# A decoder layer: the normed rows of the second layer norm on ScalarE, the gated context planes on GpSimd

### What is the reference?

```python
def _layernorm(x, eps=1e-05):
    m = jnp.mean(x, axis=-1, keepdims=True)
    v = jnp.var(x, axis=-1, keepdims=True)
    return (x - m) / jnp.sqrt(v + eps)

def kan_linear(x, base_w, spline_w, spline_scaler):
    base = jax.nn.silu(x2) @ base_w.T
    bases = b_splines(x2, make_grid(in_f))          # 8 planes
    ...
    return base + spline

x = x + self_attention(_layernorm(x), ...)
x = x + cross_attention(_layernorm(x), ctx_1024, ctx_1024, ...)   # this norm is "norm2"
x = x + ffn(_layernorm(x), ...)
```

### What does the change do?

Step 9 of norm2 leaves VectorE. VectorE computes instead one more 128x1 column, the shift -(mean * r2), and ScalarE makes the normed rows as scale * x + bias from two columns. The base planes of the context go from VectorE to GpSimd, as two operations each, (tanh + 1) * 0.5 and then times ctx. The factor 0.5 is thereby in the plane, and GpSimd no longer halves the summed base weight. GpSimd does tile 0 after the base sum, and tile 1 after four of the eight scaled planes of the x weights. The other operations stay in their order.

```diff
+            def dve_shift(self, dve, t):
+                v = self.v[t]
+                dve.wait_ge(self.step[t], 9)
+                nc.vector.tensor_scalar(v[:, 15:16], v[:, 6:7], v[:, 14:15], -1.0, ALU.mult, ALU.mult).then_inc(self.step[t], 1)
+
+            def act_normed(self, act, t):
+                v = self.v[t]
+                act.wait_ge(self.step[t], 10)
+                nc.scalar.activation(self.xn[t][:], x[:, t], ACT.Identity, bias=v[:, 15:16], scale=v[:, 14:15]).then_inc(self.normed.sem, 1)
...
 # GpSimd
-                nc.gpsimd.tensor_tensor(base[:, 1], base[:, 1], base[:, 2], ALU.add).then_inc(base_summed, 1)
-                pool.wait_ge(base_summed, 1)
-                nc.gpsimd.tensor_scalar(kan_w(1, NB), base[:, 1], 0.5, None, ALU.mult).then_inc(kan_w_ready[1], 1)
-                for c in PLANE_ORDER:
+                nc.gpsimd.tensor_tensor(base[:, 1], base[:, 1], base[:, 2], ALU.add).then_inc(kan_w_ready[1], 1)
+                def gate_ctx(t):
+                    await_(pool, ctx_kan.tanh_out, t)
+                    plane = ctx_kan.planes[t][:, NB]
+                    nc.gpsimd.tensor_scalar(plane, plane, 1.0, 0.5, ALU.add, ALU.mult).then_inc(gate_halved, 1)
+                    pool.wait_ge(gate_halved, t + 1)
+                    nc.gpsimd.tensor_tensor(plane, plane, ctx_t[:, t * P:(t + 1) * P], ALU.mult).then_inc(ctx_kan.silu.sem, 1)
+                gate_ctx(0)
+                for n, c in enumerate(PLANE_ORDER):
+                    if n == 4:
+                        gate_ctx(1)
                     scale(0, c, kan_w(0, c), kan_w_ready[0])
...
 # ScalarE
                 ctx_kan.act_fold(act, 1, 0)
+                norm2.act_normed(act, 0)
                 norm2.act(act, 0)
...
                 x_kan.act_tanh(act, 0)
+                norm2.act_normed(act, 1)
                 norm2.act(act, 1)
...
 # VectorE
-                norm2.dve(dve, [0])
-                ctx_kan.dve_silu(dve, 0)
+                for n in range(9):
+                    norm2.dve_step(dve, 0, n)
+                norm2.dve_shift(dve, 0)
                 self_att.dve_divide(dve, 1)
...
-                norm2.dve(dve, [1])
-                ctx_kan.dve_silu(dve, 1)
+                for n in range(9):
+                    norm2.dve_step(dve, 1, n)
+                norm2.dve_shift(dve, 1)
```

More of the change, by code:

```diff
@@ L167, in build @@
         ctx_v_scaled = sem("ctx_v_scaled")
-        base_summed = sem("base_summed")
+        gate_halved = sem("gate_halved")
         kan_w_ready = [sem(f"kan_w_ready{n}") for n in range(2)]
@@ L194, in __init__ @@
                 self.bank_of = bank_of
-                self.v = [sb(f"{name}_v{t}", [P, 15]) for t in range(NT)]
+                self.v = [sb(f"{name}_v{t}", [P, 16]) for t in range(NT)]
                 self.xn = [sb(f"{name}_xn{t}", [P, D]) for t in range(NT)]
```

### Where does the old version spend its time?

How to read it: one execution, slowest core, us unless ns; L and a number is a source line. 1 busy time by engine, 2 the same in 40 slices (tenths; PEclk the granted TensorE clock), 3 DMA queues, 4 the chain that set the end, 5 groups by cost and what they waited for, 6 DMA issues and landing times.

```text
span 114.1 us, 2517 instructions; the slowest of 8 cores (110.6 to 114.1 us)
## 1 busy us (share of the span) xinstructions
PE 100.8 (88%) x883; PEld 78.4 (69%) x883; DVE 78.0 (68%) x251; ACT 67.4 (59%) x169; POOL 43.2 (38%) x58
## 2 busy tenths in 40 slices
PE   5999999999993798749999999789999899896891
PEld 2355767677892798649999987457777655664680
DVE  1907878938686149898690448498797687899721
ACT  5018996676864679419600003977698998992210
POOL 7140989999999999990000000000000000000000
PEclk9999999999999589985999999999999999999999
DMA  3899999999930000000000000000000000000001
GB/s 79 163 246 294 300 338 311 328 315 323 330 128 0 0 6 0 0 0 0 0 6 0 0 0 0 0 0 6 0 9 0 0 3 0 6 0 0 0 0 46
DMA packets 3180, 9.23 MB, mean 81 GB/s; under 512 B 352, under 2 KB 1632, under 8 KB 3168
## 3 DMA queue, kind: packets, MB, share of 16 engines
q1 hardware_dynamic: 3168, 9.08, 26.3%
HBM read 8.94 MB, written 0.13 MB: 80 GB/s over the span
## 4 chain that ended last, share of the span: by engine, by line
PE 62%; DVE 19%; ACT 12%; issue 4%; ACTq 0%; DVEq 0%
PE bank L938 11%; PE bank L334 9%; PE bank L943 7%; PE bank L183 7%; PE bank L452 7%; PE bank L420 6%; DVE norm_xn L230 4%; PE bank L363 3%; PE bank L987 3%; ACT exps L323 2%; PE bank L375 2%; ACT ctx_kan_u L504 2%; DVE ctx_kan_planes L548 1%; ACT ctx_kan_u L498 1%; ACT probs L344 1%
## 5 line engine op out<-in xcount | busy, mean ns | idle before, releaser
L732 POOL TENSOR_TENSOR spl<-spl,scaler 128x384 f32<-128x384 f32 x24 | 23.4, 1008 | 3.3 <-DMA spl<-in_spline 3.3
L334 PE MATMUL bank<-consts,exps 128*128 128x128 f32 x112 | 16.3, 278 | 1.1 <-ACT exps L323 0.8
L323 ACT ACTIVATE exps<-bank,cross_row_max 128x256 f32<-128x256 f32 x32 | 13.4, 482 | 5.1 <-DVE cross_row_max L463 5.0
L334 PEld LDWEIGHTS bank<-consts,exps 128*128 128x128 f32 x112 | 12.4, 141 | 4.6 <-ACT exps L323 3.2
L463 DVE CUSTOM_DVE_ANT_0 bank<-bank,mask_q 128x256 f32<-128x256 f32 x32 | 12.6, 455 | 3.1 <-PE bank L452 3.1
L348 DVE COPY probs<-bank 128x512 f32<-128x512 f32 x15 | 10.3, 688 | 5.8 <-PE bank L334 4.9
L323 ACT ACTIVATE exps<-bank,self_row_max 128x128 f32<-128x128 f32 (+1 forms) x32 | 11.2, 453 | 1.9 <-DVE self_row_max L430 1.9
L938 PE MATMUL bank<-ctx_kan_planes,spl 128*128 128x128 f32 x64 | 9.5, 296 | 0.4 <-issue 0.4
L183 PE MATMUL bank<-idle_in 128*128 128x512 bf16 x26 | 8.7, 498 | 1.2 <-DVE idle_in L1142 1.2
L344 ACT ACTIVATE probs<-bank 128x512 f32<-128x512 f32 x13 | 7.8, 599 | 2.7 <-PE bank L334 2.5
L938 PEld LDWEIGHTS bank<-ctx_kan_planes,spl 128*128 128x128 f32 x64 | 8.6, 209 | 0.7 <-issue 0.7
(11 more groups left out here) (135 smaller groups left out, 203.7 us busy)
## 6 DMA issues: line engine op xcount, KB each, us to landing
spl<-in_spline SPq DMA_DIRECT2D x6, 768.0 KB, 12.4
out_w<-in_out_w SPq DMA_DIRECT2D x1, 640.0 KB, 20.6
scaler<-in_scaler SPq DMA_DIRECT2D x3, 192.0 KB, 9.0
base<-in_base SPq DMA_DIRECT2D x1, 576.0 KB, 14.1
rope_c<-in_rope SPq DMA_DIRECT2D x1, 576.0 KB, 19.3
ffn_i<-in_ffn SPq DMA_DIRECT2D x1, 576.0 KB, 21.3
uniform<-in_uniform SPq DMA_DIRECT2D x1, 256.0 KB, 8.2
mask_q<-in_mask_q SPq DMA_DIRECT2D x1, 256.0 KB, 19.7
```

The costliest lines, as they stand in the source:

```text
L323: last = nc.scalar.activation(exps[u % len(exps)][:, g * w:(g + 1) * w], bank[:, g * w:(g + 1) * w], ACT.Exp, bias=self.row_max[t][:, h:h ...
L334: last = nc.tensor.transpose(banks[self.turn_bank[u]][:, b * P:(b + 1) * P], exps[u % len(exps)][:, b * P:(b + 1) * P], ident)
L732: nc.gpsimd.tensor_tensor(dst, kan_w(r, c), scaler[:, r], ALU.mult).then_inc(done, 1)
```

### How long did it take before?

| what | us |
| --- | --- |
| measured, median of 3 (lowest to highest) | 115.4 (115.3 to 116.66) |
| the profiled execution, its time | 115.89 |
| its span on core 5, the slowest and the one profiled (mean granted clock 0.970) | 114.1 |
| span of cores 0, 1, 2, 6 (clock 0.970 to 0.984) | 113.3, 113.5, 113.2, 113.7 |
| span of cores 3, 4, 7 (clock 1.000) | 110.9, 110.6, 110.7 |
| busy on core 5: TensorE, VectorE, ScalarE, GpSimd | 100.8, 78.0, 67.4, 43.2 |

### Did it help?

New time over old: 0.971, so faster.

The kernel takes 112.33 us (median of four, 112.31 to 116.34), and the kernel before, in the same comparison, 115.74 us (115.3 to 116.66). The ratio is 0.971, 95% interval 0.963 to 0.979: faster by 2.9%. The execution of 116.34 us, in which two cores ran at a mean clock of 0.88, is left out of the ratio.

What follows compares the result with a forecast made beforehand. The prediction took one VectorE instruction at both norms, held up by GpSimd, to bound the kernel. Tile gains of 0.9 and 2.1 us sum to 3.0; with 0.5 for the clock, 115.4 - 3.0 - 0.5 = 111.9 us, range 110.3 to 113.3.

Steps and rivals of the forecast that it cites:

- the 2 us of the normed rows: At both norms, one VectorE instruction takes 2.08 us (tile 0) and 2.03 us (tile 1), read as held up by GpSimd.
- a gain of 0.9 us: Tile 0: ScalarE makes the rows by 35.05, so the transposition starts near 35.1 instead of 35.97.
- a gain of 2.1 us: Tile 1: the context plane leaves the queue behind the norm, and the transposition moves up by 2.1 us.
- the gated plane waited because it stood behind the norm: Tile 1: the rows hold up the gated context plane queued behind them on VectorE; TensorE idles 2.28 us for it.
- the clock 0.5 us on the slowest core: After the two idle stretches the clock falls to 0.50; shorter idle time gives back perhaps 0.5 us on the slowest core.
- the cores with full clock 1.9 us: Cores with full clock gain less, some 1.9 us, but do not set the time.
- several us of slack: GpSimd's list grows by less than 1 us net and has several us of slack before the products of x.

### Why was the prediction right, and which of its steps missed?

The main cause of the measured 3.4 us (115.74 to 112.33) is that VectorE no longer runs instructions that GpSimd holds up at the two places where TensorE waits for VectorE. The normed rows of a tile take 0.34 us on VectorE with GpSimd at rest, and took 1.6 to 2.9 us in tile 0 on all cores and 2.0 to 2.2 us in tile 1 on five of eight. Two runs show it with the rows left on VectorE. With VectorE's list untouched and GpSimd made to wait for the rows of tile 1, they took 0.34 to 0.35 us on all cores and the kernel 114.37 instead of 116.31 us. With the gates (the products (tanh + 1) * ctx that make the base planes of the context) on GpSimd and the rows left on VectorE, but with one of their two tensor operands in PSUM, they took 0.35 us beside a busy GpSimd, and the kernel 110.03 instead of 116.52 us. The same two-tensor form with both operands in SBUF, and the gates left on VectorE, gave 115.97 us instead of 116.31, with holds of up to 2.5 us.

The Trainium skill, "SBUF — State Buffer", section "Who interferes with whom", says that a VectorE instruction with two SBUF inputs, or in a mode that uses both ports, contends with GpSimd, and one with at most one SBUF input outside those modes does not. The run with the operand in PSUM agrees: 0.35 us. The page also says that whoever issues first has the port pair for its whole instruction, and the other one is blocked. Here the two differ from the page, and the measurement decides: the wait was longer than one GpSimd instruction, up to 3.4 us over several that followed each other without a gap, of about 1.0 us (or 0.44 us) each; and gates with two SBUF inputs that came in the middle of GpSimd's work took 0.28 us on some cores, as if alone.

Point by point:

- The prediction read the 2 us of the normed rows as VectorE held up by GpSimd, from the end of the rows within 0.1 us of the end of GpSimd's run. Right: with GpSimd paused there, the rows took 0.34 us.
- It gave tile 0 a gain of 0.9 us, with the rows as a fifth ScalarE operation of 0.32 us. Measured 0.80 us on the slowest cores (2.18 to 1.38 us from the last statistic to the transposition). ScalarE's operation with a column for scale and a column for bias took 0.48 us and not 0.32 us. The 0.32 us was a quarter of a row of four that overlap (1.27 us); each of the four takes 0.39 us by itself.
- It gave tile 1 a gain of 2.1 us, as neither the rows nor the gate waits on VectorE any more. Measured 2.04 us (2.87 to 0.83 us).
- It said that the gated plane waited because it stood behind the norm. So it did in the kernel before, but the step missed that the gate is itself held, though that cost nothing in the sum. With only the rows moved to ScalarE the gate, 0.28 us when it is not held, took 2.67 us on core 0, and the kernel took 115.64 us (111.59 to 115.77). The gate reads two tensors from SBUF and is held just as the rows are, so the rows could not be moved alone.
- It gave the clock 0.5 us on the slowest core and treated it as a separate term. The size is about right: the slowest core's span fell from 114.1 to 110.5 us, 3.6 us, of which the two waits are 2.8; the clock's second fall (0.50 from 52 to 54 us on core 5) is gone. The tie between the two was missed. In the kernel before, the five cores whose clock fell behind tile 0 (0.50 to 0.52 from 38 to 40 us) came to the rows of tile 1 more than 1 us behind the start of GpSimd's run of eight, and all five were held; the three others came 0.1 us behind it and were not. With the clock kept up by idle matmuls in the kernel before, six of eight cores escaped the hold and spanned 110.1 to 111.0 us; two did not, and the kernel still took 115.9 us (113.41 to 117.07).
- It gave the cores with full clock 1.9 us and said that they do not set the time. Cores 3, 4 and 7 went from 110.9, 110.6 and 110.7 to 108.5, 108.4 and 109.1 us, 1.6 to 2.4 us each.
- It gave GpSimd several us of slack. Right: GpSimd's busy time went from 43.2 to 43.4 us, the gated plane of tile 1 was there 4.5 us before TensorE used it (42.35 and 46.90 us on core 6), its list paused 1.20 us for the tanh of tile 1 on core 6, and the scaled x weights were done at 46.2 us, where TensorE first used them at 49.95.

What is left in the kernel after the change is on one core of eight, or two: the clock still falls behind the idle time of tile 0 and the wait of 1.01 us in the attention tail, and that core ends 1.4 to 2.1 us behind the others. What picks the core stays open, as the length of the idle time alone does not: all eight cores idle 0.77 or 0.78 us and then 1.01 us there, and in the kernel before a core that idled 1.09 us for the rows of tile 0 fell to 0.50 while one that idled 1.81 us stayed at 1.00.

### What carries over to other kernels?

When a VectorE instruction takes several times as long as its equals, lay GpSimd's timeline beside it: if it ends in a gap of GpSimd's list, it was probably held, which a pause of GpSimd there can test. What helped here was to have at most one plain SBUF operand (the other in PSUM), to move the instruction to ScalarE, or to leave a gap in GpSimd's list there. Look for the next instruction of that kind in the queue before crediting the move, since the hold can pass on to it. And where eight cores share one program, read all of them: the same instruction at the same offset was held on one core and not on the next, and the slowest sets the time.

### What did the runs show of the hardware that was not expected?

- A hold does not end with the GpSimd instruction in progress. With only the gates moved to GpSimd the rows of tile 0 took 3.28 us on core 5, across four GpSimd instructions without a gap, and ended where GpSimd waited for a semaphore of its own.
- An instruction that comes within 0.1 us of the start of a GpSimd run can go through in 0.45 to 0.47 us beside it (0.34 alone), or be held to the end of the run: 0.47 and 3.35 us on two cores, each 0.06 us behind the start. One that comes in the middle of a run can go through as well. In the kernel after the change, VectorE's gate for the normed x (two tensors from SBUF) came in the middle of GpSimd's run of eight on all cores and took 0.28 to 1.22 us. What decides between them stays open. The timelines of core 1, then of core 3:

```profile
47.02 3.42 POOL L780 TENSOR_TENSOR kan_wo<-out_w 128x128 f32<-128x128 f32 x8
...
49.01 0.28 DVE L532 SCALAR_TENSOR_TENSOR x_kan_planes<-x_kan_planes,norm_xt 128x128 f32<-128x128 f32 x1
```

```profile
46.40 3.37 POOL L780 TENSOR_TENSOR kan_wo<-out_w 128x128 f32<-128x128 f32 x8
...
48.70 1.22 DVE L532 SCALAR_TENSOR_TENSOR x_kan_planes<-x_kan_planes,norm_xt 128x128 f32<-128x128 f32 x1
```

- In the traces of all these runs, every hold of the rows or of a gate of over 1 us began beside a TENSOR_TENSOR of GpSimd. Beside a TENSOR_SCALAR of GpSimd on 128x384 (1.16 to 1.19 us) the normed rows took 0.44 to 0.46 us on all eight cores with only the gates moved, and the gate 0.28, 0.28 and 0.51 us on three cores with only the rows moved. That GpSimd's form makes the difference is not shown, as no run changed it.
- Not held in the same stretches were VectorE's instructions on single columns (0.15 to 0.28 us), the statistics over 128x128 (0.28 to 0.29 us), and the spline masks, which read one tensor from SBUF and one from PSUM (0.88 us for four).
- An operation of ScalarE on 128x128 took 0.48 us with columns for both scale and bias. With a column for the bias alone one takes 0.39 us, and four in a row 1.26 us, since they overlap.
